# Grouped-query cross-attention on one core: where the pads, the first scan pieces, the next batch's loads and one extra GpSimd addition are issued

**Profiler page.** One profiled execution on the slowest core, in us unless ns is written; L12 is line 12 of the kernel. 1 busy time (PEld: TensorE's weight loads), 2 busy tenths in 40 slices (PEclk: granted clock), 3 DMA queues, 4 the chain that ended last, 5 costly groups with the idle time before them and its releaser, 6 DMA issues.

```text
span 1175.2 us, 29548 instructions
## 1 busy us (share of the span) xinstructions
PE 1089.6 (93%) x10984; PEld 376.2 (32%) x10984; DVE 1010.1 (86%) x2199; ACT 983.6 (84%) x1850; POOL 263.6 (22%) x445
## 2 busy tenths in 40 slices
PE   4447999999999999999999999999999999998995
PEld 2012333333333333333333333333333333332332
DVE  6767799988999999998999899999999899999911
ACT  1466789988998889988999789988999789988894
POOL 4000241035101341024211351015210351012000
PEclk8558899999999999999999999999999999999997
DMA  5992024220342124220342215320242214220000
GB/s 173 323 303 52 18 66 137 67 57 21 86 128 66 50 66 138 67 62 17 74 137 64 58 37 163 71 60 18 66 138 68 63 24 113 68 60 21 3 2 11
DMA packets 58387, 94.43 MB, mean 80 GB/s; under 512 B 10681, under 2 KB 44481, under 8 KB 58241
## 3 DMA queue, kind: packets, MB, share of 16 engines
q1 hardware_dynamic: 51312, 70.86, 24.0%
q10 hardware_dynamic: 3728, 14.67, 3.7%
q0 software_dynamic: 3200, 6.98, 1.8%
HBM read 57.71 MB, written 2.10 MB: 51 GB/s over the span
## 4 chain that ended last, share of the span: by engine, by line
PE 74%; DVE 11%; issue 8%; DMA 5%; ACT 1%; ACTq 1%; POOL 0%; DVEq 0%; POOLq 0%
PE PO L587 32%; PE PM L550 17%; PE PX L579 16%; DVE masked L862 8%; DMA probs<-in_mask_flat 4%; PE PX L527 4%; PE PX L610 1%; PE PX L631 1%; PE PX L516 1%; DVE peaks L862 1%; DMA bkv_sb<-in_bkv 1%; ACT probs L793 1%; PE PX L538 1%; ACT probs L757 1%; PE PM L561 0%
## 5 line engine op out<-in xcount | busy, mean ns | idle before, releaser
L862 DVE CUSTOM_DVE_ANT_1 masked<-PM,mask_sb 128x802 bf16<-128x802 f32 x1024 | 964.0, 989 | 90.0 <-PE PM L550 77.8
L793 ACT ACTIVATE probs<-PX 128x512 f32<-128x512 f32 (+1 forms) x1664 | 886.3, 595 | 73.0 <-PE PX L579 63.9
L587 PE MATMUL PO<-probs,v_op 128*32 128x256 f32 x6656 | 518.0, 391 | 0.5 <-ACT o_sb L763 0.5
L550 PE MATMUL PM<-k_op,q_op 48*128 48x401 bf16 x2048 | 364.2, 346 | 47.4 <-DVE peaks L862 25.9
L579 PE MATMUL PX<-q_op,k_op 51*128 51x512 bf16 (+1 forms) x1664 | 344.5, 386 | 10.1 <-POOL flag L986 9.1
L587 PEld LDWEIGHTS PO<-probs,v_op 128*32 128x32 f32 x6656 | 139.0, 108 | 215.4 <-issue 149.4
L550 PEld LDWEIGHTS PM<-k_op,q_op 48*128 48x128 bf16 x2048 | 101.1, 94 | 303.9 <-DVE peaks L862 184.9
L579 PEld LDWEIGHTS PX<-q_op,k_op 51*128 51x128 bf16 (+1 forms) x1664 | 112.9, 95 | 187.4 <-ACT probs L793 155.0
L977 POOL TENSOR_TENSOR att<-oq_sb,recip 128x128 f32<-128x128 f32 x32 | 12.9, 404 | 446.1 <-DVE recip L898 446.1
L862 DVE DVE_READ_ACCUMULATOR2_ANT peaks<- 128x1 f32 x1024 | 84.8, 83 | 0.0
L947 POOL CAST max_part<-neg_max 128x16 bf16<-128x16 f32 x32 | 6.3, 196 | 271.0 <-DVE neg_max L872 271.0
(11 more groups left out here) (70 smaller groups left out, 343.4 us busy)
## 6 DMA issues: line engine op xcount, KB each, us to landing
probs<-in_mask_flat ACTq DMA_DIRECT2D x16, 800.5 KB, 12.3
ctxT_sb<-in_ctxT SPq DMA_DIRECT2D x24, 400.0 KB, 8.0
k_op<-k_op SPq DMA_DIRECT2D x62, 150.1 KB
maskT_sb<-in_maskT SPq DMA_DIRECT2D x8, 896.0 KB, 6.3
mask_sb<-in_maskN POOLq DMA_DIRECT2D x8, 800.5 KB, 7.4
mask_sb<-in_maskN SPq DMA_DIRECT2D x8, 800.5 KB, 4.8
q_op<-q_op SPq DMA_DIRECT2D x62, 96.0 KB
maskT_sb<-in_maskT SPq DMA_DIRECT2D x8, 640.0 KB
```

Source lines behind the costliest of these rows:

```text
L550: last = nc.tensor.matmul(PM[mod][:, h, 0:MB + 1], lhsT=q_op[p][u][TILE * h:TILE * h + PAD, col:col + P], rhs=k_op[p][u][TILE * h:TILE * h ...
L587: last = nc.tensor.matmul(PO[32 * j:32 * j + VW, a:a + L], lhsT=v_op[p][0:n, st, j % 2, :], rhs=probs[0:n, ring, j, a:a + L], start=st == ...
L793: nc.scalar.activation(probs[0:n, (ST * p + st) % PRING, half * 2 + u, :], PX[use % 3][0:n, :], ACT.Exp).then_inc(px_taken, 1)
L862: nc.vector.tensor_tensor_reduce(out=masked[:, mod], in0=PM[mod][:, :, 0:MB + 1], in1=twice, scale=1.0, scalar=LOWEST, op0=ALU.add, op1=AL ...
```

**Starting point.**

| what | value |
|---|---|
| median of 3 runs | 1176.71 us (1175.31 to 1177.38) |
| profiled execution, its own time | 1177.03 us |
| its span in the trace | 1175.2 us |
| TensorE busy (PE) | 1089.6 us, 93% |
| VectorE busy (DVE) | 1010.1 us, 86% |
| ScalarE busy (ACT) | 983.6 us, 84% |
| GpSimd busy (POOL) | 263.6 us, 22% |
| mean granted TensorE clock | 0.959 |

**Reference program.**

```python
q = hidden_state @ Wq + bq
k = encoder_hidden_state @ Wk + bk
v = encoder_hidden_state @ Wv + bv
...
scores = jnp.einsum('bkgld,bksd->bkgls', q, k) * scale
scores = scores + encoder_attention_mask[:, :, None, :, :]
attn = jax.nn.softmax(scores, axis=-1)
out = jnp.einsum('bkgls,bksd->bkgld', attn, v)
out = out.transpose(0, 3, 1, 2, 4).reshape(b, l, H)
out = out @ Wo + bo
x = out + hidden_state
mu = jnp.mean(x, axis=-1, keepdims=True)
var = jnp.var(x, axis=-1, keepdims=True)
return (x - mu) * jax.lax.rsqrt(var + EPS) * gamma + beta
```

**Modification.** The ones in the operands of pairs 2 and 3 are filled by VectorE behind its splits of Q and K, no longer by GpSimd. ScalarE issues the loads of scan pieces 0 and 1 between its evacuations of K and V; the other three of the ring stay where they were. SyncE places the operands of pair 2 right after those of pair 1, and issues the loads of batch 1 (x and context) and of the turned mask behind them. GpSimd adds two columns of constants into a scratch tile right behind the reduction that makes the flag; nothing reads that tile.

```diff
+        warm = sb("warm", [P, LT])
...
-            for p in range(1, 2):
+            for p in range(1, PAIRS - 1):
 
                 sp.wait_ge(pads_ready[p], 1)
                 load_slot(0, p)
             load_x(1)
             load_maskT(0, 0)
             load_maskT(0, 1)
-            for p in range(2, PAIRS - 1):
-                sp.wait_ge(pads_ready[p], 1)
-                load_slot(0, p)
...
                     take_kv(k, PX[n % 3], n)
+                    if k % 2:
+                        scan_load(k // 2)
...
-            for n in range(SCAN_RING):
+            for n in range(2, SCAN_RING):
                 scan_load(n)
...
-            for p in range(2):
+            def pads(p):
                 for u in range(2):
                     last = nc.vector.memset(k_op[p][u][:], 1.0)
                 last.then_inc(pads_ready[p], 1)
+
+            for p in range(2):
+                pads(p)
             split_q(dve, nc.vector, 0, PROJECTION.index(("Q", 1)))
             for h, c in enumerate((1, 3)):
                 split_k(dve, nc.vector, 0, h, PROJECTION.index(("KV", c)))
+            for p in range(2, PAIRS):
+                pads(p)
...
-            for p in range(2, PAIRS):
-                for u in range(2):
-                    last = nc.gpsimd.memset(k_op[p][u][:], 1.0)
-                last.then_inc(pads_ready[p], 1)
...
             raise_flag()
+
+            nc.gpsimd.tensor_tensor(warm[:], minus_half[:], minus_half[:], ALU.add).then_inc(const_step, 1)
```

**Forecast.** The prediction took three waits at the start as the bound, with TensorE nearly always busy from about 130 us. Gains of 10 + 6.5 + 2 = 18.5 us gave 1158 us, range 1152 to 1166.

**After the run.** The kernel now needs 1.3% less time.

The changed kernel takes 1162.12 us (median of four runs; 1160.81 to 1163.79) against 1177.05 us before (four runs; 1175.31 to 1179.88): ratio 0.9872, 95% interval 0.9848 to 0.9896, or 14.9 us less. The span of the profiled execution went from 1175.2 to 1161.9 us.

What follows compares the result with a forecast made beforehand.

Steps and rivals of the forecast that it cites:

- The cast on VectorE would shrink and the operands land 3 us sooner.: At the start: without GpSimd's fills, VectorE's first split cast takes half a microsecond, not 4.48; operands land some 3 us sooner.
- The wait behind the reduction would move to the scratch tile, for 6.5 us and 2 us of clock.: Behind the flag's reduction: the scratch addition takes GpSimd's 7.5 us wait, saving TensorE 6.5 us and 2 us of clock dip.
- The scan would end before the first peaks, and the peaks' own end would then be the bound, worth 10 us.: At TensorE's 9.1 us flag wait: the mask scan ends before the first peaks, whose end then bounds; 10 us gained.
- two early pieces relieve the scan: In the mask scan: two of 16 pieces go out while the DMA is nearly idle; part of the 10 us.
- 3.4 MB moved behind the scan and one slot's operand loads moved into it would shorten it: In the scan's loads: about 3.4 MB of next batch's context and turned mask go behind, one slot's operands in; within 10 us.
- About 1 us for reading the flag: Between the peaks' end and TensorE going on: about 1 us, taken off the 9.1 us flag wait.

**Why the prediction had the cause right and one of its terms wrong.**

The main cause of the gain is the scratch addition behind the reduction that makes the flag: it takes the wait of some 7 us that GpSimd's first addition or subtraction has there, at a time when nobody needs GpSimd; in the kernel before, TensorE waited 6.5 us on it. Alone it took 9.2 us off (1169.49 against 1178.66 us). The rest, 6.3 us in the trace, is an earlier flag (TensorE goes on at 77.28 us in place of 83.60), and it comes from the early scan pieces and the moved fills. 14.9 us were measured where 18.5 were forecast; the time lay inside the range, and the missing part is in the flag.

- *The cast on VectorE would shrink and the operands land 3 us sooner.* Right, and too low: the cast went from 4.48 to 0.43 us and the peaks began 4.9 us sooner, at 31.39 us (at 31.30 to 32.61 us in the traces of four variants with the same fills, so 3.7 to 5.0 us sooner). With the fills put back on GpSimd the cast took 4.56 us again, the peaks began at 37.20 us and the kernel took 1166.11 us, 4 us more.
- *The wait behind the reduction would move to the scratch tile, for 6.5 us and 2 us of clock.* Right: from the flag to the first context projection the trace shows 43.41 us before and 35.35 us after, so 8.1 us against 8.5 (6.5 of wait, 1.6 for the rest). The dip of the clock to a mean of 0.76 in 118 to 130 us is gone; it reads 1.00 there, with the change and with the scratch addition alone.
- *The scan would end before the first peaks, and the peaks' own end would then be the bound, worth 10 us.* This step failed. TensorE's last peak matmul ahead of the flag ended at 69.5 us, and it still waited 7.8 us; the scan ended at 75.5 us. The term measured 6.3 us.
- Within that term, *two early pieces relieve the scan* was right: without them TensorE went on 4.3 us later and the kernel took 1167.95 us. *3.4 MB moved behind the scan and one slot's operand loads moved into it would shorten it* was wrong: with the order of before put back the kernel took 1162.35 us, the same time. From the tenth piece, read about when the two orders part, to the last one it took 18.9 us with the new order (54.66 to 73.52 us) and 17.4 us with the old one (54.05 to 71.42). Bytes were the wrong measure of what the operand loads cost. In 66 to 70 us the DMA share was 0.55 at 174 GB/s while the last pieces were outstanding, the very last for 13.4 us; with these operand loads and all that follows them held until the scan was over, the last pieces came every 1.95 us, the tenth to the last took 15.6 us (54.12 to 69.70) and the scan ended at 71.7 us. These operand loads read 8 partitions each. The Trainium skill, "DMA: Bandwidth & Descriptors", section "Why a DMA increments its semaphore by 16 and not by 1", says that such a transfer is spread over the largest number of engines, up to 16, that divides the slowest dimension on both sides, so over 8 here. The share of 0.55 agrees with that; no view here shows the single engines.
- *About 1 us for reading the flag* left out a wait. In no trace did GpSimd's reduction across partitions begin sooner than 5.6 us behind the operation ahead of it, the issue of the first pair's maxima. With the operand loads held back, the scan had then been over for 3.3 us: its end at 71.7 us moved TensorE's resumption only from 77.28 to 76.39 us and the time to 1161.05 us. With a copy in place of the reduction on that same kernel (it leaves out the sum over the partitions), the copy began 0.2 us behind the scan's end, TensorE went on at 73.47 us and the time was 1157.05 us. How much of these 4 us is the reduction's is not shown, as the maxima were issued 2.3 us sooner in that trace too (65.83 against 68.17 us). That the DMA issue itself is not what holds GpSimd shows in the changed kernel, where another operation follows such an issue after 0.08 us. The Trainium skill, "GPSIMD Engine Reference", section "Instruction dispatch", gives a first call of freshly loaded code a load of about 6 us that has no row in the profile. The 5.6 and 5.96 us ahead of the reduction agree with it, and the 6.7 to 7.7 us of the first addition behind it may be of the same kind; that it is code that is loaded no row here names.

So the flag has two bounds, the scan and the reduction's own readiness. The second counts from the issue of the first pair's maxima, and so moves with the start of the peaks; the end of the peaks ahead of the flag, which the prediction took for the bound, was never reached. What stays open is how the 6.3 us divide: the fills moved both bounds at once, and the single gains (4.3 us for the early pieces, 3.6 us for the fills) add up to more than the 6.3 us that they bring together.

**What to carry to other kernels.**

An idle gap of several microseconds marked "issue" behind a rare GpSimd operation is a cost that a scratch operation can take while nobody waits for that engine. Look for such a gap ahead of the operation too; whether an earlier scratch reduction would take the one found here was not run. When a wait is shortened, list every bound of its end (here the load, the reduction's own readiness, the matmuls) and take the latest, and not the one that the chain names today. Loads over few partitions beside wide ones are weighed by what they do to the last wide piece, since their bytes and the mean DMA share hide it. A difference of 1 or 2 us between single traces is first held against the points that both kernels share: here the peaks began at 31.30 to 32.61 us in five kernels with the same fills.

**What the runs showed of the hardware that was not expected.**

GpSimd's reduction had a wait on both sides, and the forecast knew only the one behind it: ahead of it 5.6 us passed although the scan was over. The wait behind it met the first addition or subtraction, not the first instruction: in the kernel before, a cast ran in 0.20 us at 109.74 us, and the subtraction behind it then stood for 7.46 us. A VectorE cast that met a row of four GpSimd fills was held until the last of them was done: it began at 11.59 us and ended at 16.07, just behind the last fill at 15.79 us, and took 4.48 us for 0.43 us of work. And the next batch's wide loads stretched the scan less than one slot's operand loads did: from the tenth piece to the last it took 17.4 us beside the wide loads, 18.9 us beside the operand loads and 15.6 us beside neither, in one trace of each (a second trace beside the operand loads has 18.9, a second beside neither 14.9).
